# A woven attention layer: key masks issued behind their projections, VectorE steps with one SBUF operand, a GpSimd subtraction in quarters

## The diff under test

The multiplications of the keys for tiles 0 to 2 (and of the global keys `kg`) are issued at the end of a pass, each group as soon as its projection is stacked, and no longer at the start of the next pass; TensorE waits only for tile 3. Several VectorE steps change form. The minimum of `amin` and `gmin`, and the maximum of the null scores and `peak`, become reductions over one tile whose last axis holds both. The layer norm's scaling (`ln_apply`) walks its 128 columns with a stride of 64. The product with the token before (`prev`) moves from VectorE to ScalarE, which reads it from PSUM, and the copy `xt` falls away. GpSimd makes `pl` in four instructions of 256 columns instead of one of 1,024. The orders of all four engines are drawn up anew (that of GpSimd is shown).

```diff
@@ -60,24 +60,24 @@
         "FFPPPPPPPPPPPPPPPPPPPPPPPPPPPPPPPPPPPPPPPPPPPPPPPPPPPPPPSSSSSSSSSSSSSSSSSSSSSSSSSSSSSSSSSSSSSSSS"
         "VVVVVVVVVVVVVVVV"),
     "POOL": (
-        "FFFFFFFFFFFFFFFFFFFFFFFFFFFFFFFFFFFFFFFFFPPPPPPPPPPPPPPPPPPPPPPPPPPPPPPPFFFFFFPFFFFFFFFFFFFFFFFF"
-        "FFFFFFFFFFFFFFFFFFFFFFFFFFFFFFFFFFFFFFFFFFFFFFFFFFFFFFFFFFFFFFFFFFFFFFFFPPPPPPPPPPPPPPPPPPPPPPSS"
-        "SSSSSSSSSSSSSSSSSSSSSSSSSSSSSSSSSSSSSSZZZZZZZZZZZZZZZZZZZZZZZZZZZZZZZZZZZZZZZZZZZZZZZZZZZZZZZZZZ"
+        "FFFFFFFFFFFFFFFFFFFFFFFFFFFFPPPPPPPPPPPPPPPPPPPPPPPPPPPPPPPPPFFFFFFFPFFFFFFFFFFFFPPPPPPPPPPPPPPP"
+        "PPPPPSSSSSSSSSSSSSSSSSSSSSSSSSSSSSSSSSSSSSSSSFFFFFFFFFFFFFFFFFFFFFFFFFFFFFFFFFFFFFFFFFFFFFFFFFFF"
+        "FFFFFFFFFFFFFFFFFFFFFFFFFFFFFFFFFFFFFFZZZZZZZZZZZZZZZZZZZZZZZZZZZZZZZZZZZZZZZZZZZZZZZZZZZZZZZZZZ"
         "VVVVVVVVVVVVVVVV"),
...
@@ -271,8 +271,8 @@
         va = sb("va", [P, T, H, DA + 1])
         vg = sb("vg", [NG * H, H, DA + 1])
         kg = sb("kg", [P, GR * (NG * H + GR)], F16)
-        gmin = sb("gmin", [P, H])
-        amin = sb("amin", [P, 2, H])
+        amin = sb("amin", [P, 2, H, 2])
+        low_a = sb("low_a", [P, H, 2])
         lift_a = sb("lift_a", [P, GR, 32], F16)
         pg = sb("pg", [NG * H, P])
         ot = sb("ot", [P, S])
@@ -282,9 +282,7 @@
 
         vbh = sb("vbh", [P, T, H, DV], F16)
         vbl = sb("vbl", [P, T, H, DB], F16)
-        snb = sb("snb", [P, 2, T, NN, HH])
-        floor = sb("floor", [P, T, H])
-        peak = sb("peak", [P, T, H])
+        tops = sb("tops", [P, 2, T, HH, NN + 1])
         lift = sb("lift", [P, 2, T, P], F16)
         nt = sb("nt", [P, 2, T, NN * HH])
         pn = sb("pn", [P, T, 3, 32])
@@ -366,7 +364,6 @@
         vb_lo = sem("vb_lo")
         b_filled = sem("b_filled")
         b_null = sem("b_null")
-        b_floor = sem("b_floor")
         b_peak = sem("b_peak")
         b_lift = sem("b_lift")
         b_aug = sem("b_aug")
@@ -395,9 +392,9 @@
                 self.xn = sb(f"{name}_xn", [P, T, D])
 
                 self.mixed = space[:, 0:2 * S].rearrange("p (k s) -> p k s", k=2)
-                self.prev, self.kr, self.ka, self.ez = [space[:, j * S:(j + 1) * S] for j in range(2, 6)]
-                self.xt = space[:, 6 * S:7 * S + 1]
-                self.gate, self.gv = self.kr, self.prev
+                self.kr, self.ka, self.ez = [space[:, j * S:(j + 1) * S] for j in range(2, 5)]
+                self.prev = space[:, 5 * S:7 * S].rearrange("p (k s) -> p k s", k=2)
+                self.gate, self.gv = self.kr, self.prev[:, 0, :]
                 self.banks = banks
                 self.var_ready = own("var_ready")
                 self.rstd_ready = own("rstd_ready")
@@ -694,7 +691,7 @@
                 for k in range(NN):
                     v.tensor_scalar(aug_n[:, k, :], key_rows[:], (k - NN - S + 1) / 1024.0, None, ALU.mult)
                 for r in range(HH):
-                    ins = v.tensor_scalar(aug_k[:, r, :], key_f[:], key_rows[:, r:r + 1], fold[:, r:r + 1], ALU.mult, ALU.add)
+                    ins = v.tensor_scalar(aug_k[:, r, :], key_f[:], key_rows[:, r:r + 1], fold[:, r:r + 1], ALU.mult, ALU.subtract)
                 done(ins)
 
                 done(v.tensor_scalar(blk[:], ident[:, 0:H], WS, None, ALU.mult))
@@ -833,22 +830,21 @@
                         nc.gpsimd.tensor_tensor(km[0:ROWS, kt % 3, g * GR:(g + 1) * GR, :],
                                                 ka4[0:ROWS, g, kt * P:(kt + 1) * P].unsqueeze(1).broadcast_to([ROWS, GR, P]),
                                                 head_rows[0:ROWS, :].unsqueeze(2).broadcast_to([ROWS, GR, P]),
-                                                ALU.mult).then_inc(a_masked, 1)
+                                                ALU.mult).then_inc(a_masked if kt == 3 else a_keys, 1)
 
                     def front(n):
-                        if n == A0:
-                            for g in range(GR):
-                                mask_keys(0, g)
-                            for g in range(GR):
-                                mask_keys(1, g)
-                            for r in range(GR):
-                                own = kg[0:ROWS, :].rearrange("p (g c) -> p g c", g=GR)[:, :, r:r + NG * H:H]
-                                ins = nc.gpsimd.tensor_tensor(own, ka4[0:ROWS, :, 0:NG * STRIDE:STRIDE],
-                                                              head_rows[0:ROWS, r:r + 1].unsqueeze(2).broadcast_to([ROWS, GR, NG]),
-                                                              ALU.mult)
-                            ins.then_inc(a_keys, 1)
-                            for g in range(GR):
-                                mask_keys(2, g)
+                        if 8 <= n < 12:
+                            g = n - 8
+
+                            pool.wait_ge(a_stacked, g + 1)
+                            for kt in range(3):
+                                mask_keys(kt, g)
+                            if g == GR - 1:
+                                for r in range(GR):
+                                    own = kg[0:ROWS, :].rearrange("p (g c) -> p g c", g=GR)[:, :, r:r + NG * H:H]
+                                    nc.gpsimd.tensor_tensor(own, ka4[0:ROWS, :, 0:NG * STRIDE:STRIDE],
+                                                            head_rows[0:ROWS, r:r + 1].unsqueeze(2).broadcast_to([ROWS, GR, NG]),
+                                                            ALU.mult)
                         if A0 <= n < AM and STEPS_A[n - A0][0] == "score":
                             t = STEPS_A[n - A0][1]
                             i, g, c = UNITS_T[t]
@@ -868,8 +864,10 @@
                         f = n // 2
                         if n % 2:
                             pool.wait_ge(b_phi, f + 1)
-                            nc.gpsimd.tensor_tensor(pl[:, f % RING, :], pf[:, f % 3, :], ph[:, f % RING, :], ALU.subtract
-                                                    ).then_inc(b_plo, 1)
+                            for j in range(4):
+                                s = slice(256 * j, 256 * j + 256)
+                                ins = nc.gpsimd.tensor_tensor(pl[:, f % RING, s], pf[:, f % 3, s], ph[:, f % RING, s], ALU.subtract)
+                            ins.then_inc(b_plo, 1)
 
                     run("POOL", front, proj, nothing, scores, nothing)
 
@@ -906,7 +904,8 @@
                     def a_peaks(u):
                         i, h0, nh = UNITS_A[u]
                         w = min(i + 1, 2) * P
-                        pe.wait_ge(a_masked, GR * i + (h0 + nh - 1) // GR + 1)
+                        if i == 3:
+                            pe.wait_ge(a_masked, h0 // GR + 1)
                         pe.matmul(SA[:, 0:nh * w], identb[:], mask_a[:, 2 * P - w:2 * P].unsqueeze(1).broadcast_to([P, nh, w]),
                                   start=True, stop=False, skip_group_check=True)
                         for c in range(w // P):
@@ -922,7 +921,6 @@
 
                     def a_glob(i):
                         n = 2 * (i - 1) * H
-                        pe.wait_ge(a_keys, 1)
                         for g in range(GR):
                             ins = pe.matmul(SA[:, 0:n], qa4[:, g, i * P:(i + 1) * P], keys_at(g, n),
                                             start=(g == 0), stop=(g == GR - 1))
@@ -1244,7 +1242,9 @@
                             root(st, k)
                         if n == 4:
                             act.wait_ge(st.turned, k)
-                            copy(st.xt[:, 1:1 + S], b0[:]).then_inc(st.f_xt, 1)
+                            for j in (1, 0):
+                                act.activation(st.prev[:, j, 1:S], b0[:, 0:S - 1], ACT.Identity, scale=colx[:, 1 + j:2 + j]
+                                               ).then_inc(st.f_xt, 1)
                         if n == 6:
                             act.wait_ge(st.f_k, 1)
                             act.activation(st.kr[:], b1[:], ACT.Relu).then_inc(st.f_relu, 1)
@@ -1400,8 +1400,9 @@
                         v.wait_ge(st.var_ready, k)
                         v.wait_ge(st.rstd_ready, k)
                         for t in range(T):
-                            ins = v.tensor_scalar(dst[:, t, :], src[:, t, :], st.mv[:, t, 0:1], st.rstd[:, t:t + 1],
-                                                  ALU.subtract, ALU.mult)
+                            ins = v.tensor_scalar(dst[:, t, :].rearrange("p (a b) -> p b a", b=2),
+                                                  src[:, t, :].rearrange("p (a b) -> p b a", b=2),
+                                                  st.mv[:, t, 0:1], st.rstd[:, t:t + 1], ALU.subtract, ALU.mult)
                         ins.then_inc(st.ln_ready, 1)
 
                     def mix(st, k, n, src, dst):
@@ -1410,15 +1411,13 @@
                             ln_stats(st, src)
                         if n == 2:
                             ln_apply(st, k, src, st.xn)
```

(60 more changed lines are left out.)

## The computation

```python
x = x + attention_a(ln(x))  # 16 heads of 8; causal window of 128 keys, and every 64th key as a global key; softmax; projection
x = x + ffn(ln(x))          # token shift, then sigmoid(xr Wr) * (relu(xk Wk)**2 Wv)
x = x + attention_b(ln(x))  # layer norm, 16 heads of 64, l2-normed q and k, two null keys per head, ALiBi, causal softmax, projection
x = x + ffn(ln(x))
# in ffn:  xr = mu_r * x + (1 - mu_r) * x_prev;  xk = mu_k * x + (1 - mu_k) * x_prev
```

## The kernel as it stood

| | |
|---|---|
| time, median of 3 runs | 3231.04 us (3229.42 to 3232.47) |
| the profiled execution, and its span | 3229.67 us, 3227.8 us |
| busy, share of the span | PE 83%, DVE 66%, ACT 55%, PEld 51%, POOL 39% |
| mean granted TensorE clock | 0.901 of full speed |
| `pl` on POOL, 1,024 columns (x320) | 2133 ns each |
| `kql` on POOL, 512 columns (x256) | 1158 ns each |
| `km` on POOL, 512 columns of f16 on 96 partitions (x256) | 1037 ns each |
| DVE `amin` reductions from PSUM (x448) | 687 ns each |

### Profiler output for the unedited kernel

The page is one execution under the profiler, slowest core; times in us unless marked ns, Lnnn a source line. Parts: engine busy times, 40 slices in busy tenths (PEclk is TensorE's granted clock), DMA queues, the critical chain, the costliest instruction groups (busy, mean ns, idle before and its releaser), DMA issues. The chain is left out here.

```text
span 3227.8 us, 83792 instructions
## 1 busy us (share of the span) xinstructions
PE 2682.2 (83%) x34975; PEld 1658.4 (51%) x34975; DVE 2123.2 (66%) x4400; ACT 1783.2 (55%) x2771; POOL 1249.1 (39%) x976
## 2 busy tenths in 40 slices
PE   2769798897979979798897979979797997979867
PEld 1335546364554736456463554636455473655626
DVE  6276685757758575685857668575675857668563
ACT  1246566474555646465474645647465564646645
POOL 2024334362442535244262433435244253434324
PEclk8779899898989989899898989989898998989888
DMA  1000000000000000000000000000000000000000
GB/s 36 4 1 2 9 2 8 2 6 5 2 9 2 6 5 6 5 2 9 2 6 5 2 9 2 5 5 6 5 2 9 2 5 5 2 9 2 8 1 5
DMA packets 21118, 17.13 MB, mean 5 GB/s; under 512 B 1872, under 2 KB 20464, under 8 KB 20592
## 3 DMA queue, kind: packets, MB, share of 16 engines
q1 hardware_dynamic: 20720, 11.28, 1.2%
HBM read 7.08 MB, written 4.19 MB: 3 GB/s over the span
## 5 line engine op out<-in xcount | busy, mean ns | idle before, releaser
L871 POOL TENSOR_TENSOR pl<-scratch,ph 128x1024 f16<-128x1024 f32 x320 | 681.4, 2133 | 404.4 <-ACT ph L512 404.4
L833 POOL TENSOR_TENSOR km<-front_space,head_rows 96x512 f16<-96x512 f16 x256 | 259.3, 1037 | 992.6 <-POOLq L1647 517.6
L864 POOL TENSOR_TENSOR kql<-scratch,kqh 128x512 f16<-128x512 f32 x256 | 289.8, 1158 | 551.5 <-ACT kqh L512 551.5
L1374 ACT ACTIVATE scratch<-scores_b 128x1024 f32<-128x1024 f32 x320 | 327.3, 1023 | 130.6 <-PE scores_b L1158 124.6
L1587 DVE TENSOR_REDUCE peak<-peaks_b 128x2 f32<-128x1024 f32 (+2 forms) x384 | 321.2, 864 | 102.4 <-PE peaks_b L1118 101.8
L1440 DVE TENSOR_REDUCE amin<-peaks_a 128x2 f32<-128x512 f32 (+1 forms) x448 | 307.6, 687 | 119.4 <-PE peaks_a L914 117.9
L1299 ACT ACTIVATE front_space<-scores_a 128x512 f32<-128x512 f32 x448 | 266.4, 595 | 207.0 <-PE scores_a L949 203.8
L512 ACT ACTIVATE ph<-scratch 128x1024 f16<-128x1024 f32 x320 | 337.9, 1056 | 14.1 <-PE out_b L1182 9.3
L910 PE MATMUL peaks_a<-mask_a,identb 128*128 128x512 bf16 x448 | 193.0, 431 | 157.1 <-POOL km L833 95.7
L1180 PE MATMUL out_b<-vbh,ph 128*128 128x65 f16 x2560 | 289.3, 195 | 0.0
L1182 PE MATMUL out_b<-vbh,pl 128*128 128x65 f16 x2560 | 288.7, 195 | 0.0
(11 more groups left out here) (319 smaller groups left out, 7026.9 us busy)
## 6 DMA issues: line engine op xcount, KB each, us to landing
x_in<-in_L_attn_a_x SPq DMA_DIRECT2D x17, 256.0 KB, 2.7
out<-x_b SPq DMA_DIRECT2D x16, 256.0 KB, 2.3
kqh<-in_L_attn_b_Wkv SPq DMA_DIRECT2D x1, 1024.0 KB, 4.8
scratch<-in_L_attn_b_Wq SPq DMA_DIRECT2D x1, 512.0 KB
wout<-in_L_attn_b_Wout SPq DMA_DIRECT2D x1, 512.0 KB
scratch<-in_L_attn_a_Wqkv SPq DMA_DIRECT2D x1, 192.0 KB
nv_sb<-in_L_attn_b_null_kv SPq DMA_DIRECT2D x12, 4.0 KB
wproj<-in_L_attn_a_Wproj SPq DMA_DIRECT2D x1, 64.0 KB
```

The costliest lines, as they stand in the source:

```text
L833: nc.gpsimd.tensor_tensor(km[0:ROWS, kt % 3, g * GR:(g + 1) * GR, :], ka4[0:ROWS, g, kt * P:(kt + 1) * P].unsqueeze(1).broadcast_to([ROWS, ...
L864: nc.gpsimd.tensor_tensor(kql[:, a % 8 // 4, pair_of(a), :], raw[:, a % 8, :], kqh[:, a % 8 // 4, pair_of(a), :], ALU.subtract).then_inc(b ...
L871: nc.gpsimd.tensor_tensor(pl[:, f % RING, :], pf[:, f % 3, :], ph[:, f % RING, :], ALU.subtract).then_inc(b_plo, 1)
L1374: act.activation(pf[:, f % 3, :], Z1[:], ACT.Exp).then_inc(b_exp, 1)
```

## Forecast, written ahead of the run

VectorE was taken to set the pace where attention A's minima run beside the back's projections. Gains of 5 us (waits) and 2 us (masks), 7 us x 16 sequences, made 112 us: 3120 us, range 3050 to 3195.

## On the chip

The kernel now needs 4.5% less time.

The changed kernel takes 3087.03 us (median of 4 runs, 3084.15 to 3089.29) against 3231.76 us before: a ratio of 0.9553, 95% interval 0.9536 to 0.9569, so 144.7 us less. All of it lies in the loop: from one start of the back's first layer norm to the next, 15 passes took 192.1 us each and now take 182.4 us.

A forecast was written before the change was run, and what follows sets the result against it.

The forecast's parts named there:

- Waits for GpSimd on VectorE's path: VectorE's layer norms, minima and maxima: at some 0.3 us each they gain 9 us per sequence, 5 us of it on the path.
- the maximum of the second half: Among VectorE's maxima, read as waiting for GpSimd: the new form was to gain 2 x 0.8 us per sequence.
- The minima: VectorE's minima in attention A, read as waiting for GpSimd: the new form was to gain 2 x 1.1 us per sequence.
- The layer norms: VectorE's layer-norm steps on 128 columns: the new form was to gain 4 x 0.8 and 4 x 0.5 us per sequence.
- The key masks: TensorE's wait for them, 6 us per sequence, mostly the restart of the loop: 2 us per sequence counted as gained.
- The quarters: GpSimd's four pieces: 0.55 us more per tile, 11 us per sequence, but 25 us idle in front; counted as nothing.
- the feared outcome of 3295 us: Quarters make GpSimd the slowest link between exponential and value product: 176 us paid over 320 tiles; chance of slower 0.11.

## Looking back

### Why the prediction was right on the time, and where its sum was wrong

The forecast was 3120 us (3050 to 3195) and the kernel took 3087.03 us, 4.5% faster than before.

The main cause, measured: in the kernel before, small steps of VectorE stood still under GpSimd's instructions, TensorE idled behind them and then ran at half clock. The new forms of the steps (put alone into the kernel before: 3111.07 us, 120 us less) and the new orders of the engines (alone: 3111.82 us, 118 us less) both take such stalls away, the one since the reduction that makes the maximum doesn't wait (0.25 us under GpSimd's instructions, where the old form took 2.02) and since quarters hold VectorE up for less, the other since the steps meet GpSimd idle or nearly done. TensorE's idle gap at three places, us in a pass of the loop (passes 4 to 14):

| TensorE waits behind | before | forms alone | orders alone | changed |
|---|---|---|---|---|
| the minima of attention A | 3.27 | 3.05 | at most 0.41 | at most 0.41 |
| the maximum of attention B's second half | 1.98 | none | 0.70 | none |
| the layer norm of the front | 2.66 | 0.45 | 0.38 | 0.30 |

Together forms and orders give 145 us and not 238, since a gap can be closed only once. The split of the span shows the same: TensorE's busy time, for the same matmuls, falls by 78 us with the orders, by 63 us with the forms and by 63 us with the whole change, so the clock is given back once; the rest of the span falls by 40, 56 and 78 us.

- *Waits for GpSimd on VectorE's path, 5 us per pass, from a removal of 9 us of which about half was counted.* The mechanism was right, the size too small: the forms alone gave 8 us per pass (120 us over 15). The term was priced at the length of the waits or less. The step that failed is this pricing: a wait of 2.0 us at the maximum of the second half cost 4.6 us, because TensorE idled for 1.98 us and then worked at a granted clock of 0.50. With nothing but the minima and maxima made reductions the kernel before took 3161.69 us, 69.5 us less, and it was made at that place: lined up matmul by matmul, its passes ran level with the old ones up to there.
- *The minima, two waits of some 1.1 us per pass, counted as gained.* By itself this form gave nothing in the old orders: the two steps behind the reduction took over the wait, 2.04 and 1.07 us. Only the new order frees them, where the old two-operand form takes 0.17 us too.
- *The layer norms, 5 us per pass, by their new form.* The form, a walk with a stride of two, does nothing: under whole subtractions a piece takes 809 ns with it and 808 ns without. What GpSimd runs meanwhile does it. In the front's layer norm the quarters cut four pieces from 4.43 to 2.22 us in the old orders, which makes the other 50 of the forms' 120 us; the new orders alone cut them to 2.05 us. The layer norm at the start of a pass gains by the masks' move (820 to 339 ns a piece), and the one at the end loses by it. The Trainium skill, page "VectorE: DVE Perf Modes", section "Mode 2×_2P — use both read ports for one tensor", asks for that mode that source and destination lie in SBUF and that the outermost dimension is even (or equal in both), and names no step. That a strided piece waits as long as an unstrided one, 809 against 808 ns, fits that.
- *The key masks, 2 us per pass.* Neutral: in the old orders all the other forms took 3111.07 us without the move and 3114.38 us with it. The back's two opening layer norms are done 8.3 us into a pass and not 11.3, but at the end of the pass its last layer norm lies under the masks. The kernel after there, VectorE and GpSimd:

```profile
1267.06 3.44 DVE L1403 TENSOR_SCALAR back_xn<-x_b,back_mv,back_rstd 128x128 f32<-128x128 f32 x4
...
1263.40 12.01 POOL L830 TENSOR_TENSOR km<-front_space,head_rows 96x512 f16<-96x512 f16 x12 [8.69 <-DVE front_space L1493]
```

  Four pieces take 3.44 us where the kernel before needed 1.12, and TensorE is again granted less there (1.00 from 1272 to 1288 us, the same stage, with the new orders alone):

```profile
1268.00:1272.00 4.00, 1.44 (x6) 0.84 0.01 2
1272.00:1276.00 4.00, 4.00 (x18) 0.74 0.01 4
```

  From the addition of attention B to the end of the second ffn the pass takes 16.0 us on the mean, before 13.0. So about 3 us are won at one end and given back at the other.
- *The quarters, nothing.* Right for their cost: the feared outcome of 3295 us, with GpSimd as the slowest link, did not come, for it had the idle time. Their gain was not seen: in the old orders they carry the 50 us of the front's layer norm. In the new orders, which have freed it already, they give nothing: with whole subtractions the changed kernel takes 3086.02 us.
- *The new orders were not in the sum at all.* They are the term that was missing: where the step forms alone leave 3111 us, the orders (with the masks) bring 24 us more, and without any new form they bring 118 us.

That the forecast came so near is luck in part: the maximum was priced too low and the orders at nothing, the minima and the masks too high, and the layer norms gained by the quarters and the orders instead of by their form.

Open: which letters of the new orders matter, and what else the orders change beside these three gaps, was not tried apart. The product moved to ScalarE was not run alone either; in the old orders the line-up by matmuls leaves it some 0.3 us of a pass.

### What to carry to other kernels

When a small VectorE step takes five or ten times its usual time, look at what GpSimd runs at that moment: if both end together, the step waited. Then another form helps: a reduction, or an operand in PSUM (of one group of steps in the kernel before that reads one operand from PSUM and one from SBUF, 77 began under GpSimd's instructions and took 746 ns, the 51 others 745). So does a shorter GpSimd instruction, or another place in the order. But the same wait can't be gained twice. Follow the chain to the last contending step, or the next one inherits the wait. Price such a wait by what TensorE does after it, and read the granted clock behind the gap, not only the gap.

### What was not expected of the hardware

A TensorE gap of 1.98 us was followed by a stretch at a granted clock of 0.50, and a wait of 2 us cost 4.6 us by it, while waits of 0.3 and 0.6 us on the mean (the changed kernel with the old minima and maxima) cost no clock. A VectorE step can wait through two GpSimd instructions in a row: with the minima as reductions in the old orders, a scaling of 16 columns began at 984.70 us under a subtraction that ended at 985.71 us, and ended at 986.74 us with the key mask behind it. And walking a layer norm's columns with a stride of two changed neither its own time (0.34 us with GpSimd idle, before and after) nor kept it from waiting (0.81 us a piece under whole subtractions with it and without).
